# Keys turned and split tile by tile during the projection, output weights gated by Pool

## What was changed

`k_rows` shrinks to two tiles. For each tile from the third on, TensorE turns the key rows of the tile two before it right behind that tile's queries, into a free part of `ps_qkv`, and VectorE writes that tile's 128 columns of `k_ext` behind its sine products. Only the last two tiles' keys are turned at the end. The four products of `wo_sb` with `ga` move from VectorE to Pool.

```diff
-        k_rows = sb("k_rows", [P, NT, 3, HD])
+        k_rows = sb("k_rows", [P, 2, 3, HD])
+        KEYS = D + P
...
-                        last = pool.tensor_tensor(k_rows[:, t, :, lo:hi], spread(co[:, H, lo:hi], 3, 1),
+                        last = pool.tensor_tensor(k_rows[:, n, :, lo:hi], spread(co[:, H, lo:hi], 3, 1),
...
+            def turn_keys(n, out):
+                return pe.transpose(out, k_rows[:, n, :, :].rearrange("p r d -> p (r d)"), kept.ident[:, :])
...
                         turn_queries(t - 2, n)
+                        turn_keys(n, ps_qkv[n][0:QROWS, KEYS:KEYS + P])
...
             pe.wait_ge(rot_used, NT + 2)
-            for g in range(NB):
-                if g >= 2:
-                    pe.wait_ge(kt_split, g - 1)
-                for j in range(TPB):
-                    last = pe.transpose(ps_t[g % 2][0:QROWS, j * P:(j + 1) * P],
-                                        k_rows[:, g * TPB + j, :, :].rearrange("p r d -> p (r d)"), kept.ident[:, :])
-                last.then_inc(kt_done, 1)
+            for n in range(2):
+                last = turn_keys(n, ps_t[n][0:QROWS, 0:P])
+            last.then_inc(kt_done, 1)
...
+            def keep_keys(t, turned):
+                at = bass.ds(t * P, P)
+                low = slice(2 * HD, 3 * HD)
+                ve.tensor_copy(k_ext[0:QROWS, at], turned[0:QROWS, :]).then_inc(kt_high, 1)
+                ve.wait_ge(kt_high, t + 1)
+                ve.tensor_tensor(k_ext[low, at], turned[low, :], k_ext[low, at].bitcast(F32), ALU.subtract).then_inc(kt_split, 1)
...
+                if not first:
+                    keep_keys(t - 2, ps_qkv[n][:, KEYS:KEYS + P])
                 ve.tensor_copy(v_ext[:, bass.ds(t, 1), 0:HD], ps_qkv[n][:, (H + 1) * HD:QKV].unsqueeze(1)).then_inc(v_read, 1)
...
-            for g in range(NB):
-                at = slice(g * BLK, (g + 1) * BLK)
-                ve.wait_ge(kt_done, g + 1)
-                ve.tensor_copy(k_ext[0:QROWS, at], ps_t[g % 2][0:QROWS, :]).then_inc(kt_high, 1)
...
+            ve.wait_ge(kt_done, 1)
+            for n in range(2):
+                keep_keys(NT - 2 + n, ps_t[n][:, 0:P])
...
+            pool.wait_ge(wo_loaded, 16)
+            for k in range(KC):
+                pool.tensor_tensor(wo_sb[:, k, :], wo_sb[:, k, :], kept.ga[:, :], ALU.mult).then_inc(wo_ready, 1)
             by_blocks(pool, unit)
...
-            ve.wait_ge(wo_loaded, 16)
-            for k in range(KC):
-                ve.tensor_tensor(wo_sb[:, k, :], wo_sb[:, k, :], kept.ga[:, :], ALU.mult).then_inc(wo_ready, 1)
```

More of the change, by code:

```diff
@@ L373, in normalise, with rotate @@
                                  ALU.subtract, ALU.mult).then_inc(xn_ready, 1)
-            def rotate(t, n):
+            def keep_keys(t, turned):
[4 more added lines that the diff above has]
+                ve.tensor_tensor(k_ext[low, at], turned[low, :], k_ext[low, at].bitcast(F32), ALU.subtract).then_inc(kt_split, 1)
+            def rotate(t, n, first=False):
                 ve.wait_ge(qkv_done, t + 1)
@@ L406, in _ @@
                 normalise_ahead(t, t % 2)
-                rotate(t, t % 2)
+                rotate(t, t % 2, t < 2)
                 if t >= 2:
@@ L421, in _ @@
                 keep_low(t, t % (2 * TPB))
-            for g in range(NB):
-                at = slice(g * BLK, (g + 1) * BLK)
-                ve.wait_ge(kt_done, g + 1)
-                ve.tensor_copy(k_ext[0:QROWS, at], ps_t[g % 2][0:QROWS, :]).then_inc(kt_high, 1)
-                ve.wait_ge(kt_high, g + 1)
-                low = slice(2 * HD, 3 * HD)
-                ve.tensor_tensor(k_ext[low, at], ps_t[g % 2][low, :], k_ext[low, at].bitcast(F32), ALU.subtract).then_inc(kt_split, 1)
+            ve.wait_ge(kt_done, 1)
+            for n in range(2):
+                keep_keys(NT - 2 + n, ps_t[n][:, 0:P])
 def attention_phase(nc, sem, kept, x, w_out, x2, q_parts, inv_rows, k_ext, v_ext, xg, out, sw_gate, sw_up, w_in, win_loaded):
```

## The computation

```python
h = _layernorm(x) * (1 + ca) + sa
qkv = h @ w_attn                      # 512 -> (16 + 2) * 32
q = q * cos + _rotate_half(q) * sin
k = k * cos + _rotate_half(k) * sin
attn = softmax(q @ k.T * hd ** -0.5)  # 16 heads, one k and one v
x = x + ga * ((attn @ v) @ w_out)
...                                   # layernorm, experts, shared expert
```

## Where the time went without the edit

| what | value |
|---|---|
| median of three runs | 4512.67 us |
| profiled execution, time / span | 4513.36 / 4511.5 us |
| TensorE busy in the span | 4336.1 us (96%) |
| VectorE, ScalarE, Pool busy | 3097.0, 3096.7, 3426.1 us |
| four query transposes of one tile (L289) | 0.60 us |
| value copy, 128x32 (L389) | 0.18 us |
| key rounding, 96x512 (L426) | 0.69 us |
| last query block, two stores | 1024 KB each |
| granted TensorE clock, 270:275, 275:345, 350:390 us | 0.94, 0.50, 1.00 |

### One profiled run, no edit

One profiled execution on the slowest core, in us unless ns is written; L12 is line 12 of the kernel. 1 busy time (PEld: TensorE's weight loads), 2 busy tenths in 40 slices (PEclk: granted clock), 3 DMA queues, 4 the chain that ended last, 5 costly groups with the idle time before them and its releaser, 6 DMA issues. The chain is left out here.

```text
span 4511.5 us, 76126 instructions
## 1 busy us (share of the span) xinstructions
PE 4336.1 (96%) x21176; PEld 2642.4 (59%) x21176; DVE 3097.0 (69%) x5330; ACT 3096.7 (69%) x6476; POOL 3426.1 (76%) x1793
## 2 busy tenths in 40 slices
PE   6869999999999999999999999999999969999998
PEld 4546666666566666666665666666666535444566
DVE  4457888788788888887887888888878622522222
ACT  1328988899889888988998898889989823100111
POOL 1318999999989989998999899899989930287011
PEclk9979999999999999999999999999999979999999
DMA  4221111010110101100111111011111022232464
GB/s 146 93 86 37 44 46 35 21 43 23 23 40 21 26 21 39 27 22 21 43 23 24 39 22 25 21 39 27 34 34 41 19 70 66 76 120 83 164 181 105
DMA packets 235842, 233.37 MB, mean 52 GB/s; under 512 B 138045, under 2 KB 138045, under 8 KB 234880
## 3 DMA queue, kind: packets, MB, share of 16 engines
q1 hardware_dynamic: 209744, 186.73, 14.6%
q0 software_dynamic: 14848, 17.12, 1.7%
q10 hardware_dynamic: 10800, 24.25, 1.5%
HBM read 132.17 MB, written 86.07 MB: 48 GB/s over the span
## 5 line engine op out<-in xcount | busy, mean ns | idle before, releaser
L648 POOL TENSOR_TENSOR pool_sum<-pool_sum,probs 128x1024 f32<-128x1024 f32 x1152 | 2745.9, 2384 | 107.1 <-ACT probs L717 0.9
L717 ACT ACTIVATE probs<-ps_s 128x512 f32<-128x512 f32 x4096 | 2127.4, 610 | 302.4 <-PE ps_s L758 287.8
L844 DVE TENSOR_REDUCE chunk_max<-ps_max 128x1 f32<-128x512 f32 x3072 | 1927.1, 683 | 457.6 <-PE ps_max L743 449.7
L743 PE MATMUL ps_max<-k_ext,q_ext 96*128 96x512 f32 x4096 | 1764.7, 433 | 44.2 <-ACT unused L692 22.4
L758 PE MATMUL ps_s<-q_ext,k_ext 98*128 98x512 f32 x4096 | 1643.3, 402 | 1.2 <-ACT probs L717 1.0
L743 PEld LDWEIGHTS ps_max<-k_ext,q_ext 96*128 96x128 f32 x4096 | 1265.9, 309 | 644.9 <-ACT unused L692 441.3
L766 PE MATMUL ps_acc<-probs,v_ext 128*32 128x512 f32 x8192 | 991.0, 602 | 1.0 <-ACT probs L717 1.0
L758 PEld LDWEIGHTS ps_s<-q_ext,k_ext 98*128 98x128 f32 x4096 | 795.1, 194 | 22.7 <-ACT probs L717 12.6
L842 DVE TENSOR_REDUCE chunk_max<-ps_max 128x1 f32<-128x1024 f32 x512 | 622.5, 1216 | 21.0 <-PE ps_max L743 20.4
L692 ACT ACTIVATE unused<-ps_max,first_bias 128x1024 f32<-128x1024 f32 x512 | 570.6, 1115 | 20.0 <-ACT first_bias L688 2.0
L766 PEld LDWEIGHTS ps_acc<-probs,v_ext 128*32 128x32 f32 x8192 | 214.9, 110 | 497.5 <-issue 496.2
(11 more groups left out here) (176 smaller groups left out, 2943.6 us busy)
## 6 DMA issues: line engine op xcount, KB each, us to landing
acc_parts<-acc_copy SPq DMA_DIRECT2D x512, 64.0 KB, 2.0
q_ext<-q_part SPq DMA_DIRECT2D x384, 64.0 KB, 1.9
q_part<-early SPq DMA_DIRECT2D x16, 1024.0 KB, 5.6
x_ring<-x SPq DMA_DIRECT2D x64, 256.0 KB, 2.7
wg<-in_L_ffn_w_gate_dram SPq DMA_DIRECT2D x16, 704.0 KB, 5.2
wu<-in_L_ffn_w_up_dram SPq DMA_DIRECT2D x16, 704.0 KB, 7.4
xg<-blank SPq DMA_DIRECT2D x16, 529.0 KB, 3.2
slot_rows<-xg SPq DMA_DIRECT2D x16, 529.0 KB, 3.9
```

What stands on the lines that cost most here:

```text
L648: pool.tensor_tensor(pool_sum[n][:, :], before[:, :], probs[POOL_FIRST + i][:, :], ALU.add).then_inc(pool_step, 1)
L717: act.activation(probs[j][:, m * BLK:(m + 1) * BLK], ps_s[:, place_of(kt, first), :], ACT.Exp, scale=SCALE).then_inc(exp_done, 1)
L743: pe.matmul(ps_max[:, i % 4, :], q_ext[n][0:QROWS, :].rearrange("r (p j) -> r p j", j=TPB)[:, :, j], k_ext[0:QROWS, part * BLK:(part + 1) ...
L844: ve.tensor_reduce(chunk_max[n][:, t, part - 1:part], ps_max[:, i % 4, :], AX.X, ALU.max).then_inc(max_done, 1)
```

## Measured

Change in run time: -0.31%.

The changed kernel takes 4498.7 us (median of seven runs, 4494.28 to 4501.28) against 4512.67 us (the kernel before, 4509.13 to 4515.82). The ratio is 0.9969 with a 95% interval of 0.9957 to 0.9980, so 14.0 us come off, with an interval of 9.0 to 19.4 us. The profiled execution took 4501.28 us, the longest of the seven, with a span of 4499.3 us.

A forecast was written before the change was run, and what follows sets the result against it. The projection tile was taken as bound by a ScalarE-TensorE circle, its period unchanged. At the seam 4.8 and 9.0 us, together 13.8, less 1 us for the half clock, gave 4500 us, 8 times in 10 between 4492 and 4508.

The forecast's parts named there:

- the per-tile key work fits into waits: Projection tile: key transpose (0.15 us) and two VectorE operations (0.56 us) fit waits of 0.80 and 3.65 us; period stays.
- the circle that the prediction named: Projection tile: ScalarE copies turned queries and modulates the next tile, TensorE projects it and turns the next queries; this bounds it.
- The counter-case: Projection: key work falls on the tile's circle, 0.71 us times 32 tiles, time 4522 us; slower by over 0.2% had 0.04.
- the query stores end the projection phase once the key tail is gone: End of projection: stores, not remaining keys, end the phase at about 284.6; 4.8 us come off, not the tail of 11.
- the first reduction comes 9.0 us sooner once Pool gates: Start of attention phase: VectorE no longer waits for and gates output weights until 302.80; first reduction 9.0 us sooner.
- the sum of 13.8 us: Seam ahead of the attention loop: total saving claimed from the earlier phase end and the earlier first reduction, 13.8 us.
- the 1 us taken off: Half clock from 275 to 349: if its end stays put, up to about 7 us is lost; 1 us counted as likeliest.

## Afterwards

### Why the prediction was right, and where its steps were off

The main cause of the gain is that VectorE no longer waits for the output weights ahead of its first reduction. With the gating moved to Pool and the keys left at the end the kernel took 4501.68 us against 4512.35 us, 10.8 us by the ratio (6.8 to 15.3), and the first reduction came 9.0 us sooner after the last query split. The forecast was 4500 us, the measured median 4498.7 us.

- That the per-tile key work fits into waits: right. The tile's period is 6.22 us after and 6.21 us before. The transpose was put at 0.15 us; TensorE's wait for ScalarE fell by 0.11 us, from 0.80 to 0.69 us. VectorE's two operations were put at 0.56 us and took 0.28 and 0.29 us, but with the gaps between them its wait for TensorE fell by 0.88 us, from 3.65 to 2.77 us. What sets the period is the circle that the prediction named, ScalarE's copy and modulation followed by TensorE's projection and query transposes; in it ScalarE waits 4.23 us per tile for TensorE, and the key transpose comes behind the query transposes that end this wait. The counter-case, in which the key work lengthens every tile by 0.71 us and the time is 4522 us, did not come.
- That the query stores end the projection phase once the key tail is gone: right in kind, its size off. 4.8 us were forecast, and the distance from the last query split to the next phase fell from 11.70 to 7.57 us, so 4.1 us. The forecast took the stores to be done at 284.6 us; in the kernel before they were issued from 278.05 us on and the sync engine's wait for them ended 7.0 us later, at 285.1 us, which is 0.5 of the 0.7 us. Dropping the tail of some 11 us could not give more, because the sync engine then waits 6.1 us for the stores. When the last block was stored in pieces of 256 KB, that wait fell to 2.6 us and the distance to 4.76 us. An estimate by the Trainium skill's page "DMA: Bandwidth & Descriptors", section "Anatomy of one DMA — SWDGE (gpsimd) path", whose fit is 2.0 us and the bytes at 436 GB/s, gives 6.8 us for the two stores of 1024 KB with the 2.0 us counted once; the fit there is for transfers that Pool issues and these come from the sync engine. The trace of the changed kernel is near it, with 7.0 us from the first issue to the landing (0.92 us of issue and 6.1 us of waiting).
- That the first reduction comes 9.0 us sooner once Pool gates: right, 9.06 us from the distances between first product and first reduction (10.34 and 1.28 us). With the keys turned tile by tile and the gating on VectorE, the kernel took 4510.43 us with the gating ahead of all reductions and 4502.04 us with it behind the first head's reductions, where it waited for nothing and cost its own 2.4 us. So the larger part of the 9.0 us, 6.5 us, was the wait for the weights' load at the head of an in-order queue. The Trainium skill's page "GPSIMD Engine Reference", section "Elementwise — side-by-side cycle accounting", has an elementwise operation with two inputs take 1.96 times as long on Pool as on VectorE. The traces agree with it, with 4.96 against 2.50 us for the four products. That longer time costs nothing here: Pool is done at 300.16 us and its next work starts at 336.64 us.
- What the sum of 13.8 us, 4.8 at the end of the phase and 9.0 at the first reduction, left out: the first maxima product came 3.99 us after the phase began, against 2.76 us before, so 1.2 us were lost there. Over the profiled executions of this study that distance runs from 2.75 to 3.99 us with the same loads, so the loss is not shown to belong to the change. The seam thus gave 12.0 us.
- The term that came out the other way is the 1 us taken off in case the end of the half clock (0.50 from 275 us on) does not move with the work. From the first score product of the attention loop on the clock stood at 0.50 for 10.9 us before, and for 5.9 us in two stretches after; it was back for good 9.3 us after that product instead of 10.9 us. So its return moved with the work, and the stretch from that product to the first attention output took 461.8 us instead of 462.3 us: nothing was lost. Over the six profiles of this study that stretch took 460.6 and 461.2 us where the half clock lasted 3.1 us, 461.3 and 461.8 us where it lasted about 6 us, and 462.3 and 462.9 us where it lasted 10 to 11 us. So 7 to 8 us more at half clock went with about 1.7 us of time.

That the median came within 1.3 us of the forecast is in part luck. The seam gave 1.8 us less than the sum, and the half clock took nothing of the 1 us allowed for it. The profiled pair also differs by 2.1 us at the start of the kernel and gives 1.8 us back from the first reduction to the end. The runs of one kernel spread over 7 us and more, and the interval of the gain is 9.0 to 19.4 us, so neither amount is put down to the change. Whether the key part alone makes the whole kernel faster is not shown by its times (4510.43 us, ratio 0.9987 to 1.0006); its 3.6 us are read from the trace. On top of the gating on Pool it goes with 3.0 us between medians (4501.68 and 4498.7 us), with ranges that overlap.

### What to carry to other kernels

Look at what heads an engine's queue at the start of a phase: a small job that waits for a late load holds everything behind it, and moving it behind other work, or to an engine that is idle there, gives back the wait and not only the job. When a serial tail is removed at the end of a phase, ask what ends last next; here it was the landing of the last stores, which let only 4.1 of some 11 us through. Work may be added to a loop if the engines that get it show a wait in every turn and it stands behind the work that the loop's circle of waits runs through; here the turn stayed at 6.2 us.

### What the runs showed of the hardware that was not expected

The granted clock came back and fell again: in the changed kernel it was 1.00 from 328 to 330 us, 0.50 from 331 to 333 us, and 1.00 from 334 us on, that is between 1.2 and 2.4 GHz; TensorE had waited 1.42 us for ScalarE, until 328.89 us, before it fell. With the gating moved to Pool and the keys left at the end the same relapse came, after a wait of 1.33 us. In the other four profiles the clock rose once in the loop's first units and stayed, though TensorE waits 1.16 us at the same place in each; with the key part alone, and with the last block stored tile by tile, the clock was already back at 1.00 before that wait ended. So the wait alone does not bring the fall, and what does was not tried.

At the start, the second product of the gates (eight matmul instructions) took 5.40 us in the two kernels whose keys are turned at the end (the kernel before, and that with only the gating moved), and 3.70 us in the four that turn them tile by tile. In all six TensorE had been idle for 2.1 us just before. In the four the clock stays at 1.00 through the product; in the kernel before it is 0.50 from 63 to 66 us. TensorE's work up to there is the same in all six, and each has one profile, so what makes the difference is open. When this product ends, the profiled pair is 2.9 us apart, and 1.7 us of that arise in it; some 0.7 us are given back by the fourth tile.
